# Output weights fetched two attention steps earlier, and the output bias split two steps earlier

## The diff under test

SyncE issues the eight loads of the output weights at steps 16 to 23 instead of 18 to 25. GpSimd clears `ones_row` and `bo_parts` and splits the bias row at step 19 instead of 21, behind the division of that step and ahead of the split of item 13 (step 20). The load of the bias row itself (step 18), and the splits of the output weights, stay where they are.

```diff
-BIAS_STEP = QK_DONE - 3
-WO_FIRST = QK_DONE - 6
+BIAS_STEP = QK_DONE - 5
+WO_FIRST = QK_DONE - 8
```

## What the kernel has to compute

```python
qkv = jnp.einsum('bsd,od->bso', x, w_qkv) + b_qkv          # x is layernorm(x)
scores = jnp.einsum('bqhd,bkhd->bhqk', q, k) * scale + alibi
scores = jnp.where(causal, scores, -1e9)
attn = jax.nn.softmax(scores, axis=-1)
out = jnp.einsum('bhqk,bkhd->bqhd', attn, v).reshape(B, S, D)
a = jnp.einsum('bsd,od->bso', out, w_out) + b_out
x = x + layernorm(a)
...
h = silu(g) * u                                            # g, u: layernorm(x) by w_gate, w_up, scaled
x = x + layernorm(jnp.einsum('ti,hi->th', h, w_down) * s_down)
```

## The kernel as it stood

| | before |
|---|---|
| median of 3 runs | 371.2 us (368.1 to 400.89) |
| profiled execution | 366.59 us; span 364.8 us, cores 360.5 to 364.8 us |
| TensorE busy | 333.5 us (91%) |
| VectorE, ScalarE, GpSimd busy | 247.6, 211.6, 134.4 us |
| chain that ended last | PE 73%, DVE 9%, ACT 5%, DMA 4%, POOL 4%, issue 4% |
| landing of output weights, 512 KB each | 6.6 us median |
| landing of `qk_dram` spills, 256 KB each | 4.3 us median |
| landing of `k_stack` loads, 256 KB each | 5.3 us median |

### One profiled run, no edit

The page is one execution under the profiler, slowest core; times in us unless marked ns, Lnnn a source line. Parts: engine busy times, 40 slices in busy tenths (PEclk is TensorE's granted clock), DMA queues, the critical chain, the costliest instruction groups (busy, mean ns, idle before and its releaser), DMA issues.

```text
span 364.8 us, 6072 instructions; the slowest of 8 cores (360.5 to 364.8 us)
## 1 busy us (share of the span) xinstructions
PE 333.5 (91%) x2112; PEld 296.5 (81%) x2112; DVE 247.6 (68%) x454; ACT 211.6 (58%) x364; POOL 134.4 (37%) x118
## 2 busy tenths in 40 slices
PE   1799999999999999999888994999999999999991
PEld 1578887898888989888667873799999999999980
DVE  4596063455574766868785858799986786868655
ACT  1532154465664656768796838567766575667312
POOL 0659469545354555679874302400000000000003
PEclk9999999999999999999998999899999999999997
DMA  6992476857373643867769424999999888720003
GB/s 195 323 319 94 128 210 190 198 184 175 105 190 93 182 126 135 175 216 218 203 141 362 173 75 138 323 323 353 307 340 350 296 324 252 287 112 0 2 0 121
DMA packets 25275, 72.42 MB, mean 199 GB/s; under 512 B 3429, under 2 KB 8693, under 8 KB 22550
## 3 DMA queue, kind: packets, MB, share of 16 engines
q1 hardware_dynamic: 25242, 71.99, 63.6%
HBM read 64.64 MB, written 7.42 MB: 198 GB/s over the span
## 4 chain that ended last, share of the span: by engine, by line
PE 73%; DVE 9%; ACT 5%; DMA 4%; POOL 4%; issue 4%; SPq 0%; DVEq 0%; ACTq 0%; POOLq 0%
PE bank L612 23%; PE bank L449 15%; PE bank L649 9%; PE bank L425 9%; PE bank L571 5%; PE bank L552 4%; PE bank L544 3%; POOL wv_lo L1182 2%; PE bank L494 2%; DMA k_stack<-qk_dram 2%; DVE probs L1004 2%; ACT pt_hi L756 2%; DMA qk_dram<-qk_parts 1%; DVE bn L884 1%; PE bank L597 1%
## 5 line engine op out<-in xcount | busy, mean ns | idle before, releaser
L1157 POOL TENSOR_TENSOR rstd<-var_eps,neg_half 128x1 f32<-128x1 f32 x10 | 5.7, 568 | 150.7 <-DVE var_eps L887 150.7
L1029 DVE TENSOR_TENSOR pt_lo<-bank,pt_hi 128x256 fp32r<-128x256 f32 x64 | 35.6, 558 | 25.1 <-ACT pt_hi L756 23.8
L965 DVE TENSOR_REDUCE w_max<-gu_raw 128x1 f32<-128x1024 int32 (+1 forms) x44 | 52.1, 1187 | 0.0
L612 PE MATMUL bank<-yt_hi,gu_hi 128*128 128x256 f32 x344 | 48.2, 283 | 0.7 <-ACT yt_hi L785 0.7
L1004 DVE CUSTOM_DVE_ANT_0 probs<-bank,mask 128x256 f32<-128x256 f32 x64 | 33.1, 554 | 22.6 <-PE bank L544 22.5
L612 PE MATMUL bank<-yt_lo,gu_hi 128*128 128x256 f32 x344 | 48.3, 283 | 0.0
L612 PEld LDWEIGHTS bank<-yt_hi,gu_hi 128*128 128x128 f32 x344 | 45.4, 191 | 2.5 <-ACT yt_hi L785 1.0
L773 ACT ACTIVATE gu_hi<-gu_raw 128x1024 fp32r<-128x1024 int32 (+1 forms) x44 | 44.9, 1030 | 0.0
L749 ACT ACTIVATE probs<-probs,neg_max 128x256 f32<-128x256 f32 x64 | 37.6, 611 | 11.9 <-DVE neg_max L1004 10.6
L612 PEld LDWEIGHTS bank<-yt_lo,gu_hi 128*128 128x128 f32 x344 | 44.3, 192 | 0.0
L1189 POOL TENSOR_TENSOR w_lo<-w_raw,w_hi 128x1024 fp32r<-128x1024 f32 x16 | 38.6, 2411 | 1.3
(11 more groups left out here) (100 smaller groups left out, 692.0 us busy)
## 6 DMA issues: line engine op xcount, KB each, us to landing
gu_raw<-in_w_gu SPq DMA_DIRECT2D x21, 1024.0 KB, 8.7
wd_raw<-in_w_down SPq DMA_DIRECT2D x22, 512.0 KB, 9.6
w_raw<-in_w_qk SPq DMA_DIRECT2D x16, 512.0 KB, 5.4
k_stack<-qk_dram SPq DMA_DIRECT2D x24, 256.0 KB, 5.3
wv_raw<-in_w_v SPq DMA_DIRECT2D x8, 512.0 KB, 11.0
qk_dram<-qk_parts SPq DMA_DIRECT2D x16, 256.0 KB, 4.3
wo_raw<-in_w_out SPq DMA_DIRECT2D x8, 512.0 KB, 6.6
q_stack<-qk_dram SPq DMA_DIRECT2D x24, 128.0 KB
```

The costliest lines, as they stand in the source:

```text
L612: mm = nc.tensor.matmul(dst, ws[:, w if whole else 0, c, :], ys[:, c, :], start=(k == 0 and c == 0 and (whole or w == 0)), stop=(k == (2 i ...
L965: nc.vector.tensor_reduce(w_max[:, 3 * j + w:3 * j + w + 1], src, AX.XY if w < 2 else AX.X, ALU.max, apply_absolute_value=True).then_inc(s ...
L1029: nc.vector.tensor_tensor(pt_lo[n % 2][at], tr_bank[i][:, 0:WIDTH[i]].rearrange("p (j q) -> p j q", q=P), pt_hi[n % 2][at].bitcast(F32), A ...
```

## Forecast, written ahead of the run

The matrix engine was taken as the chain for most of the time, dependent on weights and stacks prepared ahead. Base near 369.5, plus 2.9, plus up to 1 at step 24, gave 373.0 us, range 367.8 to 378.0.

## On the chip

The edit cost 1.7% of the run time.

The changed kernel took 374.05 us in the median of 10 runs (372.92 to 376.5), the kernel before 368.34 us in the median of 10 runs on the same chips. The ratio is 1.017 with a 95% interval of 1.013 to 1.0211: slower, by about 6 us. The slowest core of the profiled execution is core 2, with a span of 371.3 us; the same core had 363.3 us before.

What follows compares the result with a forecast made beforehand.

Steps and rivals of the forecast that it cites:

- the base: The time of the kernel before, to which the waits were added: put near 369.5 us, between the two lower times.
- GpSimd's order: Bias block ahead of items 13 and 15 on GpSimd: high weights ready at 167.4 against 164.5 wanted, about 2.9 us wait.
- The opposite case: Bias row lands by 158, block ends at 161.3, item 15 ready at 164.2, step 28's 2.51 us go: 367.5 us.
- When the row lands: Bias row's load issued at 156.62 in either kernel, plus 4.3 us: lands at 160.9, so the block ends at 164.4.
- The early weights: Output weights fetched two steps earlier: takes away no wait, only moves 512 KB transfers in the one queue.
- Steps 24 and 28: Key stack waits: up to 1 us new at step 24, item 13 landing near 176; 2.51 us at step 28 stays.

## Review

### Why the prediction was right in its time, and where its sum was wrong

The prediction was 373.0 us, slightly slower than before; the measured time is 374.05 us against 368.34. The direction held and so did one of the two mechanisms behind the loss, but that the time came within 1.1 us is in part luck, since two errors cancel: the base was put at 369.5, 1.2 us too high, and the loss at 3.5 us, where it is 5.7. (An item, below, is the queries or the keys of one group of four heads; it is spilled to DRAM and loaded back as a stack, which the scores of the group wait for.)

The loss has two causes, one for each half of the change. GpSimd, with the bias block moved ahead, stood waiting for the bias row while TensorE waited 6.04 us for weights that GpSimd had yet to split; this is what the slowest core shows. And the output weights, fetched early, held up the spills and the row's load in SyncE's queue. Either half alone cost about 1%.

**GpSimd's order: right.** The prediction said that the bias block at step 19 stands ahead of the splits of item 13 and item 15, that GpSimd there waits for the bias row, and that TensorE then waits for the high weights of item 15. All of it happened, on every core, and in the traces of the changed kernel it is the main cause of the loss: TensorE waited 2.4 to 6.2 us at that place, 6.04 on the slowest core, where it had not waited before. The opposite case, that the row lands by 158 us and nothing is lost, did not come: it landed at 163.24. (By its own terms, 369.5 less 2.51, that case would give 367.0 us, not the 367.5 that was written.)

**When the row lands: wrong, and the reason it gave too.** The prediction took the issue at 156.6 us as the same in both kernels and added 4.3 us. The landing took 4.04 us, so that term was good. The issue slipped to 159.20, because the early weight loads hold up the spill ahead of it and SyncE waits for that spill before it issues the row: from the spill to the stack load behind it took 8.3 us on the slowest core, where the same core had needed 6.0 before. The row so landed 2.3 us later than forecast, and TensorE came to the place 0.6 us earlier, at 163.94; hence a wait of 6.04 us and not 2.9. With the bias moved alone the row was issued as early as before, and the wait was 3.9 us on the slowest core and one other, 2.4 on four and none on two.

**The clock: missed.** A wait on TensorE costs more than its length if the clock falls in it. After the 6.04 us the granted clock was at half until about 175.5 us, and the step lost 8.87 us in all on the same core. The prediction priced the wait at its length. With matrix products added to fill the wait the clock stayed at 1.00, and the six products behind it took 1.62 us in place of 2.90; the time of that kernel, 373.52 us, was not clearly better, so its price is read from the traces alone.

**The early weights: put at nothing, the largest miss.** The prediction held that fetching the output weights earlier only moves transfers in the queue. With the weights early and the bias left where it was, the kernel was already 1% slower (373.46 us, ratio 1.0103, interval 1.0003 to 1.0204), with no wait for the high weights at all: TensorE waited up to 7.9 us for the key stack of step 28. Spills issued right behind 1 MB of weights took 7 us until their stack load went out, and SyncE, which waits at each, carried the delay on: on the slowest core the four last stack loads went out 3.4 to 4.9 us later than before. With the same weight loads issued behind the spills the kernel took 366.4 us (0.9962, interval 0.9924 to 1.0) and the wait was gone.

**Why the two losses do not add up.** Each part alone costs about 1% (1.0103 and 1.0114), both together 1.7%; the intervals are too wide to prove more by the times. The traces show it: in the changed kernel TensorE reaches step 28 about 8 us later because of the earlier wait, and the late stack, which had cost 7.9 us on the slowest core with the weights alone, costs 1.38 us. One stall hides the other. This is also why fetching the bias row ahead, which took the wait for the high weights away entirely, only brought the kernel to 372.86 us: the other wait came out from behind it. With both mended, the row ahead and the weights behind the spills, it took 368.11 us, ratio 0.9997 (0.9957 to 1.0037), so mending these two takes back the whole loss that can be measured. It hides a smaller one: with the weights behind the spills and the bias block left where it was the kernel took 366.4 us. The 5 us of bias work ahead of the keys' split thus cost some 1.7 us (the difference of the two medians) even with the row there in time, as a wait of 0.4 to 3.0 us at step 24.

**Steps 24 and 28: partly wrong.** Up to 1 us was forecast before step 24; no core of the changed kernel shows a wait there, since TensorE was late itself. A wait of 2.51 us at step 28 was forecast to stay; the core that had it, the slowest before, no longer waited, and the slowest core of the changed kernel waited 1.38 us, where it had waited 0.93. The reason given, a spill queued behind two weight tiles, is what the trace shows (weights issued at 183.22, spill at 184.22, stack load at 191.56).

### What to carry to other kernels

Work that waits for a transfer should not be moved ahead of work that others need on an engine that goes strictly in order, unless the transfer is known to have landed; here 4 KB held up two engines for 6 us. A prefetch that looks free is still issued into the queue of the transfers that are waited for: put it behind the short dependent ones, not ahead of them, and see what it is then ahead of: with both losses mended, the spill that followed closely on another still needed 7.4 to 9.4 us, since the weights and a stack load of the one before were issued just ahead of it. Before you mend one stall of a long chain, look for what arrives late behind it, since that wait shows only when the first is gone.

### What the runs showed of the hardware

- A spill of 256 KB or less, issued right behind two 512 KB loads of the same queue, needed 7 us until SyncE could go on (5.5 to 9.0 over all cores, for item 14); with the same loads issued behind it, 2.8 us (2.5 to 5.0). "DMA: Bandwidth & Descriptors" of the Trainium skill, in its section on queues, rings and completion order, says that each DMA engine takes the descriptors of a ring in order; these rows agree with it.
- A row of 4 KB, issued after such a load, took 4.04 us to land, near the 4.3 us median of the spills of 256 KB.
- Behind an idle stretch of 2.51 us on TensorE the granted clock was 0.50 for 2 us and 0.70 over 5 us in the kernel before (core 7, from 193 us), while behind 0.93 us idle at the same place on core 2 it was 1.00. Equal waits do not cost the same: with the bias alone moved, six products behind a wait of 2.4 us took 1.79 us on one core and 2.90 on another.
